# Stream 1's query and key stacks in the blocks of later weights, and stream 0's attention woven between stream 1's tiles

### What is the reference?

```python
# block 0: attention with 8 heads of 32, masked by adj
scores = jnp.where(mask, jnp.einsum('bhnd,bhmd->bhnm', q, k) / sqrt_dk, -jnp.inf)
out = jnp.einsum('bhnm,bhmd->bhnd', jax.nn.softmax(scores, axis=-1), v)
return jax.nn.relu(out) @ Wo
# block 1: three layers; d = 256, W1 256 to 1024, W2 1024 to 256
for l in range(3):
    scores = (x @ attn_w[l, :d])[:, :, None] + (x @ attn_w[l, d:])[:, None, :] + attn_b[l]
    scores = jnp.where(mask, jnp.where(scores >= 0, scores, 0.2 * scores), -jnp.inf)
    agg = jnp.einsum('bij,bjd->bid', jax.nn.softmax(scores, axis=-1), x)
    h = layernorm(x + agg, g1[l], beta1[l])
    ff = jax.nn.gelu(h @ W1[l] + b1[l], approximate=False) @ W2[l] + b2[l]
    x = layernorm(h + ff, g2[l], beta2[l])
# block 2: dense attention, h = x @ W.T + b, scores = (h @ attn) @ h.T, masked; elu(softmax @ h)
# block 3: Wh = h @ W, scores leaky_relu(e_i + e_j) masked; elu(softmax @ Wh)
```

### Which lines change?

Stream 1 gets stacks of its own: its queries lie in `weights_hi` and its keys in `weights_lo`, in the two blocks of the down weights of layers 1 and 2. They are brought before the other up weights are loaded, where each half was brought only when stream 0's had been used. The weights of those blocks and of layer 2's up block are loaded, cast and split once the heads' scores are done, in stream 0's first two feed-forwards, and land in another part of the arena. Stream 1's values are in a weight block too. The heads take a woven step after every tile from tile 40 (before: after every second one from tile 44), so 34 steps where there were 16, with 15 of stream 0's steps among them where there were 8. The group's sums are taken at 18 tiles in place of 20, their inverse is spread by ScalarE in place of VectorE, and ScalarE makes the high half of the heads' output. Stream 1's adjacency is loaded after the first row of maxima has landed. Some banks of PSUM are exchanged. `ORDER` is new throughout; `KEEP_WARM` is unchanged.

```diff
@@ -64,17 +64,18 @@
 K_STACK = 3 * DK
 TOP_UNIT = 2.0 ** 15
 LAST_TILE = GROUPS * TILES
-FIRST_WOVEN = LAST_TILE - TILES - 4
-LAST_STEP = LAST_TILE + 12
+FIRST_WOVEN = LAST_TILE - TILES - 8
+LAST_STEP = LAST_TILE + 10
 VALUES_AFTER = HG + 1
-TAKE_AFTER = TILES + 4
+TAKE_AFTER = TILES + 2
 TOP_AFTER = -6
 QK_0_AT = (-22, -20)
 V_0_AT = (-14, -12)
-TURN_L2W_AT = 30
+TURN_L2W_AT = 24
+SEED_AT = 36
 STAT_1_AT = -8
 NORM_1_AT = -6
 TURN_1_AT = -3
...
@@ -90,11 +91,11 @@
              ("turn", 1, 4): 6, ("forward", 1, 1): 14, ("turn", 0, 6): 6, ("forward", 0, 2): 14,
              ("tail", 1, 2): 8, ("turn", 1, 6): 10, ("dense", 0, 0): 11, ("turn", 1, 8): 19,
              ("turn", 0, 9): 4, ("turn", 1, 9): 12}
-OUTPUT_AT = (LAST_TILE - 19, LAST_TILE + 9)
-TAKE_OUTPUT_AT = (LAST_TILE - 17, LAST_TILE + 9)
-COPY_MASK_AT = (LAST_TILE - 17, LAST_TILE - 14)
+OUTPUT_AT = (FIRST_WOVEN, LAST_TILE + 7)
+TAKE_OUTPUT_AT = (FIRST_WOVEN, LAST_TILE + 7)
+COPY_MASK_AT = (LAST_TILE - 34, LAST_TILE - 6)
 WA_PARTS = 2 * ND * 2
-WOVEN = 2
+WOVEN = 1
 CONSTS = 3 + 3 * ND + L1N + 1
 DOTS = 2 * 4
 CONSTANTS_IN = (0, 0)
...
@@ -102,11 +103,11 @@
...
@@ -149,15 +150,17 @@
         MASK_T = [PR[:, i, :, :].rearrange("p t n -> p (t n)").bitcast(BF16).rearrange("p (h j n) -> p h j n", h=2, j=NT)
                   [:, 0, :, :] for i in (0, 2)]
-        V = [tT[:, :, :].rearrange("p c (a d) -> p (c a) d", a=2), Y[:, :, :]]
+        V = [tT[:, :, :].rearrange("p c (a d) -> p (c a) d", a=2),
+             WH[:, W_UP + 2, :].bitcast(F32).rearrange("p (t d) -> p t d", t=NT)]
         arena = sb("arena", [P, 12288], F32)
         ST = [arena[:, 2048 * s:2048 * s + 2048].bitcast(F16).rearrange("p (w m e n) -> p w m e n", w=2, m=2, e=2)
               for s in range(2)]
         PT = arena[:, 4096:8192].rearrange("p (i n) -> p i n", i=2 * HG)
-        QS = arena[:, 8192:10240].bitcast(F16).rearrange("p (h n) -> p h n", h=NH)
-        KS = arena[:, 10240:12288].bitcast(F16).rearrange("p (h n) -> p h n", h=NH)
+        QS, KS = ([m.bitcast(F16).rearrange("p (h n) -> p h n", h=NH),
+                   W[:, W_DOWN + 1:W_DOWN + 3, :].rearrange("p b (h n) -> p (b h) n", n=N)]
+                  for m, W in ((arena[:, 8192:10240], WH), (arena[:, 10240:12288], WL)))
         XN = [arena[:, 8192 + 1024 * s:9216 + 1024 * s].rearrange("p (t d) -> p t d", t=NT) for s in range(2)]
...
@@ -285,7 +288,7 @@
             + norm_steps + turn_steps + dense_steps + tail_steps + holding_g(elu_steps) \
             + norm_steps + turn_steps + wh_steps + product_steps + tail_steps + holding_g(elu_steps)
-        heads_steps = steps(*["UYTGN"] * ((LAST_STEP - FIRST_WOVEN) // WOVEN))
+        heads_steps = steps(*["Y"] * ((LAST_STEP - FIRST_WOVEN) // WOVEN))
         threads, done = [thread, thread, heads_steps], [0, 0, 0]
         order = [int(c) for row in ORDER for c in row]
...
@@ -315,11 +318,14 @@
         for l in range(L1N):
             SLOT[W_UP + l] = mask_self_pair[:, :, :, :, :].rearrange("p s t j q -> p (s t j q)").bitcast(F32)
             SLOT[W_DOWN + l] = arena[:, 0:2048]
+        LATE = (W_DOWN + 1, W_UP + 2, W_DOWN + 2)
+        for blk in LATE:
+            SLOT[blk] = arena[:, 2048:4096]
         KIND = {W_TAIL: "tail"} | {W_UP + l: "up" for l in range(L1N)} | {W_DOWN + l: "down" for l in range(L1N)}
         LOADS_TO = {W_TAIL: 2} | {blk + l: l + 1 for blk in (W_UP, W_DOWN) for l in range(L1N)}
-        PIECES = [(W_TAIL, 1), (W_TAIL, 2)] + [(blk, c) for blk in (W_UP, W_UP + 1, W_DOWN, W_UP + 2, W_DOWN + 1, W_DOWN + 2)
+        PIECES = [(W_TAIL, 1), (W_TAIL, 2)] + [(blk, c) for blk in (W_UP, W_UP + 1, W_DOWN) + LATE
                                                for c in range(4)]
-        SPLIT_START = [(2, 2), (5, 4), (15, 4), (20, 4), (26, 4), (32, 4), (39, 4)]
+        SPLIT_START = [(2, 2), (5, 4), (15, 4), (20, 4)]
         SPLIT_AT = [i0 + c for i0, n in SPLIT_START for c in range(n)]
         LO_DONE = {blk: max(p for p, (b, _) in enumerate(PIECES) if b == blk) + 1 for blk, _ in PIECES}
...
@@ -362,7 +368,11 @@
         def sum_banks(k):
-            return (GB, "G") if k == GROUPS - 1 else (PB, "P")
+            return (U, "U") if k == GROUPS - 1 else (GB, "G") if k == GROUPS - 2 else (PB, "P")
+        def output_banks(s):
+            return (YB, "Y") if s else (GB, "G")
         def dots_of(use):
...
@@ -497,7 +507,7 @@
             def copy_mask(s):
-                dve.wait_ge(w_lo, LO_DONE[W_UP + L1N - 1])
+                dve.wait_ge(w_lo, LO_DONE[W_UP + 1])
                 dve.wait_ge(mask_ready[s], 1)
                 v.tensor_copy(mask_self[s][:, :, :, :], mask[s][:, :, :, :]).then_inc(copy_ready[s], 1)
...
@@ -589,6 +599,7 @@
                     bounce_out(sp, 0, m)
                     sp.wait_ge(bounced[0], 16 * 2 * (m + 1))
                     bring(0, m)
+                sp.wait_ge(top_in, 16)
                 load_adj(1)
                 sp.wait_ge(mask_ready[0], 1)
                 for w, W in enumerate((L2W, L2attn, L3W)):
...
@@ -604,26 +615,26 @@
                 for l in range(L1N):
                     load_const(b1_col[:, l, :], b1[l].rearrange("(c p) -> p c", p=P), small=True)
                 load_const(l2b_col[:, :], L2b.rearrange("(c p) -> p c", p=P), small=True)
+                sp.dma_start(g2_bc[:, :, :], bcast(g2)).then_inc(g2_ready, 16)
+                sp.dma_start(beta2_bc[:, :, :], bcast(beta2)).then_inc(g2_ready, 16)
+                sp.wait_ge(top_ready, 1)
+                sp.dma_start(KS[1][K_STACK:K_STACK + 1, :, :], KS[0][K_STACK:K_STACK + 1, :, :]).then_inc(stack_in[0][1], 16)
                 for m in range(2):
                     bounce_out(sp, 1, m)
                 sp.wait_ge(bounced[1], 16 * 4)
+                for m in range(2):
+                    bring(1, m)
                 sp.wait_ge(w_lo, LO_DONE[W_UP])
                 load_weight(W_UP + 1, 0, W1[1], loaded["up"])
                 sp.wait_ge(row_max, 2 * TILES)
                 load_weight(W_DOWN, 0, W2[0], loaded["down"])
-                sp.wait_ge(sT_ps, TILES)
-                bring(1, 0)
-                sp.wait_ge(w_lo, LO_DONE[W_UP + 1])
+                sp.wait_ge(w_lo, LO_DONE[W_DOWN])
+                sp.wait_ge(row_max, LAST_TILE)
+                load_weight(W_DOWN + 1, 0, W2[1], loaded["down"])
+                sp.wait_ge(w_lo, LO_DONE[W_DOWN + 1])
                 load_weight(W_UP + 2, 0, W1[2], loaded["up"])
-                sp.wait_ge(w_lo, LO_DONE[W_DOWN])
-                load_weight(W_DOWN + 1, 0, W2[1], loaded["down"])
-                sp.wait_ge(sT_ps, 2 * TILES)
-                bring(1, 1)
-                sp.wait_ge(w_lo, LO_DONE[W_DOWN + 1])
+                sp.wait_ge(w_lo, LO_DONE[W_UP + 2])
                 load_weight(W_DOWN + 2, 0, W2[2], loaded["down"])
-                sp.wait_ge(o_lo[STREAMS - 1], 2)
-                sp.dma_start(g2_bc[:, :, :], bcast(g2)).then_inc(g2_ready, 16)
-                sp.dma_start(beta2_bc[:, :, :], bcast(beta2)).then_inc(g2_ready, 16)
                 for s in range(STREAMS):
                     for t in (0, 2):
...
@@ -658,21 +679,15 @@
                                                     ALU.subtract).then_inc(l0_lo, 1)
                     norm(1, 0)
                     for i in range(-ROW_LEAD, LAST_STEP):
-                        for blk, w, W in CAST_AT.get(i, ()):
-                            k, n = W.shape[0] // P, W.shape[1]
-                            nc.gpsimd.dma_start(WH[:, blk, w * 512:w * 512 + k * n].rearrange("p (k n) -> p k n", k=k),
-                                                W.rearrange("(k p) n -> p k n", p=P)).then_inc(cast[KIND[blk]], 16)
-                        if i == LAST_TILE - 1:
+                        for block in CAST_AT.get(i, ()):
+                            cast_block(*block)
+                        if i == SEED_AT:
                             pool.wait_ge(const_ready, 16 * CONSTS)
                             nc.gpsimd.tensor_tensor(seed_col[:, :, :], beta1_col[:, :, :], b2_col[:, :, :], ALU.add)\
                                 .then_inc(seed_ready, 1)
-                        for p, (blk, c) in enumerate(PIECES):
-                            if SPLIT_AT[p] == i:
-                                hi, lo, src = piece(blk, c)
-                                n = LOADS_TO[blk]
-                                pool.wait_ge(loaded[KIND[blk]], 16 * n)
-                                pool.wait_ge(cast[KIND[blk]], 16 * n)
-                                nc.gpsimd.tensor_tensor(lo, src, hi, ALU.subtract).then_inc(w_lo, 1)
+                        for at, (blk, c) in zip(SPLIT_AT, PIECES):
+                            if at == i:
+                                split(blk, c)
                         if i in COPY_MASK_AT:
                             self_mask(COPY_MASK_AT.index(i))
                         if i >= FIRST_WOVEN and i % WOVEN == WOVEN - 1:
...
@@ -690,6 +705,23 @@
                     yield from idle(4)
```

(101 more changed lines are left out.)

### What does the profiler show before the change?

The page is one execution under the profiler, slowest core; times in us unless marked ns, Lnnn a source line. Parts: engine busy times, 40 slices in busy tenths (PEclk is TensorE's granted clock), DMA queues, the critical chain, the costliest instruction groups (busy, mean ns, idle before and its releaser), DMA issues.

```text
span 501.9 us, 7719 instructions; the slowest of 8 cores (493.5 to 501.9 us)
## 1 busy us (share of the span) xinstructions
PE 411.4 (82%) x2760; PEld 252.6 (50%) x2760; DVE 324.7 (65%) x945; ACT 249.4 (50%) x448; POOL 82.7 (16%) x95
## 2 busy tenths in 40 slices
PE   7856895779885579979669998898997988887875
PEld 7321232224224467746546765675674744555564
DVE  5883844654636866385775478279358485689677
ACT  3421444253544474637465347645834545643682
POOL 3120805644400100001020101011000000001000
PEclk9975999699998889999989999999999999999898
DMA  8469599962002000000000000000000000000002
GB/s 224 111 168 232 105 173 247 231 106 84 1 0 65 0 1 2 1 1 0 1 1 1 2 2 0 1 0 1 2 1 1 0 2 1 0 1 1 1 1 84
DMA packets 22757, 23.34 MB, mean 46 GB/s; under 512 B 7104, under 2 KB 18624, under 8 KB 22464
## 3 DMA queue, kind: packets, MB, share of 16 engines
q1 hardware_dynamic: 18112, 19.43, 14.4%
q0 software_dynamic: 4480, 3.41, 5.0%
q10 hardware_dynamic: 128, 0.02, 0.0%
HBM read 23.09 MB, written 3.15 MB: 52 GB/s over the span
## 4 chain that ended last, share of the span: by engine, by line
PE 51%; DVE 21%; ACT 15%; issue 8%; DMA 2%; POOL 1%; SPq 0%; ACTq 0%; DVEq 0%
PE Y L802 6%; PE U L399 3%; PE Y L399 3%; PE U L401 3%; PE U L400 3%; PE Y L401 3%; PE Y L400 3%; PE G L399 3%; PE U L739 3%; PE G L401 3%; PE G L400 3%; PE P L900 3%; ACT probs L1200 3%; DMA arena<-in_L_gnn_Wo 2%; PE U L741 2%
## 5 line engine op out<-in xcount | busy, mean ns | idle before, releaser
L1548 DVE TENSOR_TENSOR arena<-U,arena 128x512 f16<-128x512 f32 x48 | 33.0, 690 | 56.4 <-ACT U L1238 56.3
L1135 ACT ACTIVATE arena<-U 128x512 f32<-128x512 f32 x64 | 36.7, 599 | 64.2 <-PE U L741 62.9
L387 POOL TENSOR_TENSOR rstd<-ve,minus_half 128x4 f32<-128x4 f32 x20 | 20.2, 1010 | 279.9 <-DVE mean_neg L516 279.9
L1238 ACT ACTIVATE arena<-U,b_col 128x512 f16<-128x512 f32 x48 | 32.9, 685 | 65.6 <-PE Y L401 51.5
L399 PE MATMUL Y<-weights_hi,arena 128*128 128x256 f16 x192 | 52.3, 273 | 1.1 <-DVE arena L1548 1.1
L400 PE MATMUL Y<-weights_lo,arena 128*128 128x256 f16 x192 | 52.3, 273 | 0.0
L401 PE MATMUL Y<-weights_hi,arena 128*128 128x256 f16 x192 | 52.3, 273 | 0.0
L399 PE MATMUL U<-hT_hi,weights_hi 128*128 128x512 f16 x120 | 45.6, 380 | 7.4 <-DVE arena L1548 3.7
L399 PE MATMUL G<-arena 128*128 128x256 f16 x160 | 45.1, 282 | 5.3 <-DVE arena L1506 4.4
L401 PE MATMUL U<-hT_hi,weights_lo 128*128 128x512 f16 x120 | 45.5, 379 | 0.0
L400 PE MATMUL U<-hT_lo,weights_hi 128*128 128x512 f16 x120 | 45.5, 379 | 0.0
(11 more groups left out here) (231 smaller groups left out, 929.5 us busy)
## 6 DMA issues: line engine op xcount, KB each, us to landing
arena<-qk_parts SPq DMA_DIRECT2D x24, 128.0 KB, 5.1
weights_hi<-in_L_gnn_W POOLq DMA_DIRECT2D x6, 512.0 KB, 9.7
mask_self<-in_L_gnn_W SPq DMA_DIRECT2D x3, 1024.0 KB, 7.9
arena<-in_L_gnn_W SPq DMA_DIRECT2D x3, 1024.0 KB, 10.8
qk_parts<-arena SPq DMA_DIRECT2D x8, 256.0 KB, 6.7
x<-in_x SPq DMA_DIRECT2D x2, 512.0 KB, 7.6
z<-in_adj SPq DMA_DIRECT2D x1, 1024.0 KB, 9.2
probs<-in_adj SPq DMA_DIRECT2D x1, 1024.0 KB, 9.0
```

Source lines behind the costliest of these rows:

```text
L1135: nc.scalar.activation(PT[:, i % (2 * HG), :], U[i % 2][:, :], ACT.Exp, scale=SCALE)\
L1238: nc.scalar.activation(dst, U[c % 2][:, :], ACT.Gelu, bias=b1_col[:, l, c:c + 1]).then_inc(g_ready[s], 1)
L1548: v.tensor_tensor(GL[:, c % 2, :], U[c % 2][:, :], GH[:, c % 2, :], ALU.subtract)\
```

### How fast was the old version?

| | before |
|---|---|
| time, median of 3 runs | 501.92 us (501.44 to 502.03) |
| profiled execution: its own time, its span | 503.68 us, 501.9 us |
| spans of the eight cores | 493.5 to 501.9 us |
| TensorE (PE) busy | 411.4 us (82%) |
| VectorE (DVE) busy | 324.7 us (65%) |
| ScalarE (ACT) busy | 249.4 us (50%) |
| GpSimd (POOL) busy | 82.7 us (16%) |
| the chain that ended last, by engine | PE 51%, DVE 21%, ACT 15%, issue 8% |

### What was predicted before the run?

The prediction took the attention over stacked heads, up to about 159 us, to be bound by TensorE. Its terms summed as 502 - 6 - 2 - 1 - 6 + 2 = 489 us, range 482 to 498.

### Did it help?

Run time went up by 2.4%.

The kernel after takes 513.93 us (median of 4 runs: 513.72, 513.72, 514.14 and 530.28) against 501.98 us before: a ratio of 1.0237, 95% interval 1.0217 to 1.0257. It is 2.4% slower. Runs in which the cores of one die show a lower clock and take some per cent longer, like the fourth here, are left out of the ratios and their intervals. The profiled run's slowest core spans 512.0 us (core 1; before it was core 0 with 501.9).

A forecast was written before the change was run, and what follows sets the result against it.

The forecast's parts named there:

- The new weave is otherwise as near to balance: Behind the heads: the new order of 396 steps was taken as balanced as the old, with no term in the sum.
- Minus 6 for the spreading copy: In the heads: ScalarE spreads the inverse sums and twelve GpSimd splits move behind the attention, removing TensorE's 6.83 us wait; minus 6.
- Minus 1: In the heads: stream 1's adjacency yields to the stacks TensorE first waits for; minus 1 us.
- minus 2: In the heads: fetching the sums two tiles earlier shortens TensorE's waits of 0.95, 0.95 and 1.33 us; minus 2.
- the forecast's rival: Stretched copy returns at stream 0's mask copy, late loads delay GpSimd's rstd, stream 0's products delay last tiles; 505 us, slower 0.07.
- Minus 6 at the end of the heads: Heads' end: fifteen instead of eight stream 0 steps run early, so its later work fills stream 1's attention gaps; minus 6.
- Plus 2 for the late weights: In the feed-forwards: twelve splits and three cast loads delay GpSimd's rstd and may stretch VectorE's copies; plus 2 us.

### Why was the prediction wrong?

The forecast was 489 us (482 to 498), faster; measured were 513.9, slower by 2.4%. The main cause is the new order in which the steps of the two streams follow each other behind the heads. With the old order put back there, and everything else of the change kept, the kernel took 503.0 us, 0.6% above the one before. With only the third layer's 77 steps of the new order put into the old kernel, that one became 1.8% slower (interval 1.3 to 2.3%), some 9 us.

- **"The new weave is otherwise as near to balance": this is the step that failed.** It put the order's effect at nothing and gave no reason. From stream 0's rstd (a step of its layer norm on GpSimd) behind feed-forward 2 to that behind feed-forward 3 took 89.4 us in place of 81.7 (medians of eight cores), and 81.7 again with the old order. In that layer the new order runs both streams' attentions together for 15 steps, the old one for none, and TensorE's waits there read as follows. VectorE works its program in order: the subtraction that frees TensorE's bank had its input by 331.1 us and stood behind the other stream's scaling and dot products until 334.5, while TensorE waited 3.1 us. The Trainium skill, PSUM — Partial Sum Buffer, section Engine vs sequencer instructions, has the queues of ScalarE, VectorE and GpSimd as strictly first in, first out; by that rule the trace agrees, as VectorE went through 3 us of the other stream's work first. A smaller part is the clock: from 320 to 340 us TensorE's granted clock was 0.83 of 2.4 GHz (it has two levels, 2.4 and 1.2 GHz) where before it was 1.00, and these were the 20 us with its waits of 2.0 and 3.1 us. Over the whole layer TensorE was busy 75.2 us in place of 74.2, so 1 us of the loss is longer matmuls and some 7 are idle time. The runs show that the order of this layer costs the time; that it does so because the two attentions meet is read from these waits, and no run changed that alone.
- **The last blocks' weave** wasn't in the forecast at all. It costs 3.5 to 3.8 us: with the old order up to feed-forward 3 alone, the rest took 124.4 us, with the old order throughout 120.9. Which steps of it cost that stays open. The meeting of attentions doesn't explain it: in the last two blocks the new order has 6 steps with both streams in an attention's softmax and weighing, and the old one 9.
- **"Minus 6 for the spreading copy": sized from one core.** ScalarE's copy takes 0.63 us, and on core 0 VectorE's had taken 6.88. But only cores 0 and 4 had such a copy in the kernel before (6.9 and 6.3 us); on the other six it took 0.4 to 2.0. They were the slowest cores, so the term was there to be won in the slowest core's time, but not on the rest. The product with group 0's values did come at 79.9 us in place of 87.5 (medians of eight cores), and most of that is not the copy's: on the six cores without the long copy it had come at 84.5 to 89.3 us, 86.1 in the median. As for the 6.88 us, GpSimd was splitting beside that copy from 84.1 to 89.7 without a break, and on the three cores where no split ran beside it the copy took 0.43. The Trainium skill, SBUF — State Buffer, section Who interferes with whom, says that VectorE in a 2-port mode and GpSimd use one shared pair of ports, and that whoever issues first holds it for the whole instruction while the other is fully blocked. Such a block agrees with the three cores; but a split took 1.12 us, and on two cores the copy stood for some five of them, which is more than waiting for one instruction. No run isolated it.
- **"Minus 1" for the later adjacency and "minus 2" for the earlier fetch of the sums: the first too small, the second about right.** The first tile of scores came at 39.2 us in place of 42.1 (medians of eight cores). From there to group 0's product it was 40.8 us, where the six cores without the long copy had taken 43.2. From group 1's product to group 2's nothing was gained (22.1 us, before 21.9). Neither edit was run alone.
- **Then the lead was given back, at the place that the forecast's rival named, but in another way.** The rival had the stretched copy return at stream 0's mask copy amid the splits, and it was stretched, to 1.63 us from 0.69, but no more than on seven cores of the kernel before. The larger cost was that the copy waited for the splits to be done, because the second up block now lands behind stream 1's stacks: 9.4 us on the slowest core, 5.4 in the median. The same product of group 1 came at 111.0 us (before 110.8), so 7.6 us of lead were gone. With that copy 14 tiles later it came at 105.6, and the kernel took 509.6 us in place of 513.9 (2.8 us less, going by each one's ratio to the kernel before). The chance of 0.07 that the forecast gave to slower was far too small for a wait that the diff had put there.
- **"Minus 6 at the end of the heads": it didn't come.** Stream 0's row scores came 15.5 us sooner in the median, but stream 1's came at 162.5 us as before. In the last group of tiles stream 0's moved work took room (from group 2's product to group 3's 16.8 us, before 14.4), and TensorE was still busy only 14.4 of the 25 us from 150 to 175 (before 13.9), since the order starts stream 1's attention only behind the heads. By feed-forward 2 nothing of the lead is left: 138.2 us for that stretch, before 137.6.
- **"Plus 2 for the late weights": no more than that, and perhaps nothing.** With the old order put back, first and second layer took 139.1 us (before 137.6), third layer and rest to 0.1 us the same; so 1.5 us at most. With the old order from the second attention to feed-forward 3 alone they took 136.9, with all late splits in them. The matmuls without use that keep TensorE at work aren't the cause either: the kernel with the old order has them all and gets its time back. They weren't run apart.

With both faults mended (old order, later mask copy) the kernel took 497.4 us, 0.5% below the one before (interval 0.3 to 0.8%). So the stacks, the late weights and the new sums are together worth some 3 us, where the forecast's terms for the whole change made 13; the heads are 4.4 us shorter (151.8 us in place of 156.2).

### What carries over to other kernels?

When two chains are woven in an order fixed beforehand, the order itself is a term of the sum, and it isn't read off how far one chain leads. Look in the trace at what stands in front of each instruction that frees something for the matmul engine. Here two attentions side by side went with such waits in the third layer; but counting such steps is no rule, as the last blocks grew slower with fewer of them. When a load is moved back in a queue, look up every engine that waits on what is done with it, and above all a lone housekeeping copy on an engine that works in order. Before a wait is priced from one core's trace, look whether the other cores have it. When parts of an order are exchanged to find a cause, look at the seam in the trace first, as it can cost what the part gains.

### What was not expected of the hardware?

Waits of 2 to 5 us of TensorE cost more than themselves here. With the old third layer's 77 steps in the kernel after, a wait of 5.4 us at 305 us was followed by eight small matmuls in 2.08 us at a granted clock of 0.50, where they take 1.16 behind a wait of 1.1 us. And the order alone moved the time on all cores alike: the third layer's stretch was 81.7 us on each of eight cores in the kernel before, and 90.6 to 90.9 with the new order of that layer in it, while the heads' end scattered from 153.3 to 161.8 us between the cores of the kernel before. One and the same copy took 0.43 us on three of those cores and 6.3 and 6.9 on two.
